# Smaller first piece of the share rows, six pieces instead of five, and earlier transposes of the last group but one

## What was changed

The pieces are bounded by `SHARE_AT`: piece 0 has one group, piece 1 three, and pieces 2 to 5 four each, in the same two buffers. Piece q is turned after chunk q - 1's build and split ahead of chunk q + 1's `me`, as before. At the end of the pass, the transposes of group 18 (`turn(NGI - 2, 0)`) are issued after the first third of the last group's `spread`, and no longer after all of it.

```diff
@@ -78,6 +78,8 @@
 PIECE = 4 * GI
 NPIECE = ITEMS // PIECE
 PG = PIECE // GI
+SHARE_AT = (0, 1, 4, 8, 12, 16, NGI)
+NSHARE = len(SHARE_AT) - 1
 HOT_I0 = 9
 HOT_G = NG - 1
 HOT = 20
@@ -138,7 +140,7 @@
         self.l_in = [Signal(ctx.enter_context(nc.semaphore(f"l_in{n}"))) for n in range(2)]
         self.m_in = [Signal(ctx.enter_context(nc.semaphore(f"m_in{n}"))) for n in range(2)]
         self.share_turned, self.share_split = signal("share_turned"), signal("share_split")
-        self.share_in = [Signal(ctx.enter_context(nc.semaphore(f"share_in{n}"))) for n in range(NPIECE)]
+        self.share_in = [Signal(ctx.enter_context(nc.semaphore(f"share_in{n}"))) for n in range(NSHARE)]
         self.me_made, self.bank_built, self.bank_read = signal("me_made"), signal("bank_built"), signal("bank_read")
         self.mixed, self.merged_up, self.merge_turned, self.merge_out = (
             signal(n) for n in ("mixed", "merged_up", "merge_turned", "merge_out"))
@@ -1304,7 +1306,8 @@
         sum_in0, sum_scanned0, sum_turned0, sum_made0, sum_kept0, sum_back0 = (
             t.at for t in (self.sum_in, self.sum_scanned, self.sum_turned, self.sum_made, self.sum_kept, self.sum_back))
         stored_shares = self.loaded.at
-        share_in0, share_turned0, share_split0 = self.share_in[0].at, self.share_turned.at, self.share_split.at
+        share_in0, share_turned0, share_split0 = [s.at for s in self.share_in], self.share_turned.at, self.share_split.at
+        groups = lambda q: SHARE_AT[q + 1] - SHARE_AT[q]
         with nc.Block() as block:
             @block.sync
             def _(sp):
@@ -1331,8 +1334,9 @@
 
                 def split_shares(q):
                     dve.wait_ge(self.share_turned.sem, share_turned0 + q + 1)
-                    self.split(lambda ins: self.link(dve, ins), ps[:, t_at(q):t_at(q) + PIECE],
-                               [self.e3[:, n, q * PIECE:(q + 1) * PIECE] for n in range(PARTS)], self.share_rest[:])
+                    n_items = groups(q) * GI
+                    self.split(lambda ins: self.link(dve, ins), ps[:, t_at(q):t_at(q) + n_items],
+                               [self.e3[:, n, SHARE_AT[q] * GI:SHARE_AT[q + 1] * GI] for n in range(PARTS)], self.share_rest[:, 0:n_items])
                     dve.sem_inc(self.share_split.sem, 1)
 
                 def merge(g):
@@ -1369,7 +1373,7 @@
                 split_shares(0)
                 for ch in range(NCH):
                     s = ch % 2
-                    if 1 < ch <= NPIECE:
+                    if 1 < ch <= NSHARE:
                         split_shares(ch - 1)
                     dve.wait_ge(self.m_in[s].sem, m0[s] + 16 * (ch // 2 + 1))
                     if ch >= 2:
@@ -1414,10 +1418,10 @@
             @block.tensor
             def _(pe):
                 def turn_shares(q):
-                    pe.wait_ge(self.share_in[q].sem, share_in0 + 16 * PG)
+                    pe.wait_ge(self.share_in[q].sem, share_in0[q] + 16 * groups(q))
                     if q >= 2:
                         pe.wait_ge(self.share_split.sem, share_split0 + q - 1)
-                    for j in range(PG):
+                    for j in range(groups(q)):
                         at = t_at(q) + j * GI
                         last = nc.tensor.transpose(ps[:, at:at + GI], self.share_rows[:, q % 2, j, :], self.ident[0:GI, 0:GI])
                     last.then_inc(self.share_turned.sem, 1)
@@ -1438,7 +1442,7 @@
                                     last = nc.tensor.matmul(ps[:, at:at + HIREL], lo_hot[:, s, item, :], me[:, s, part, item // 2, :, item % 2],
                                                             start=part == 0, stop=part == PARTS - 1)
                             last.then_inc(self.bank_built.sem, 1)
-                        if ch < NPIECE - 1:
+                        if ch < NSHARE - 1:
                             turn_shares(ch + 1)
                         if done and c == CPG - 1:
                             turn(*done)
@@ -1476,19 +1480,21 @@
                     build(g, g % 2, (g - 1, (g - 1) % 2) if g else None, (g - 2, g % 2) if g >= 2 else None)
                 for c in range(CPG):
                     spread(NGI - 1, 1, c)
-                turn(NGI - 2, 0)
+                    if c == 0:
+                        turn(NGI - 2, 0)
                 turn(NGI - 1, 1)
 
             @block.gpsimd
             def _(pool):
                 pool.wait_ge(self.loaded.sem, stored_shares)
-                for g in range(NGI):
-                    q, j = g // PG, g % PG
-                    if q >= 2 and j == 0:
+                for q in range(NSHARE):
+                    if q >= 2:
                         pool.wait_ge(self.share_turned.sem, share_turned0 + q - 1)
-                    nc.gpsimd.indirect_dma_start(
-                        out=self.share_rows[:, q % 2, j, :], out_offset=None, in_=shares,
-                        in_offset=bass.IndirectOffsetOnAxis(ap=self.tile_i[:, g:g + 1], axis=0)).then_inc(self.share_in[q].sem, 16)
+                    for j in range(groups(q)):
+                        g = SHARE_AT[q] + j
+                        nc.gpsimd.indirect_dma_start(
+                            out=self.share_rows[:, q % 2, j, :], out_offset=None, in_=shares,
+                            in_offset=bass.IndirectOffsetOnAxis(ap=self.tile_i[:, g:g + 1], axis=0)).then_inc(self.share_in[q].sem, 16)
                 if sums is not None:
                     pool.wait_ge(self.sum_kept.sem, sum_kept0 + 16)
                     for i in range(NT):
@@ -1513,10 +1519,10 @@
             self.sum_made.up()
             self.sum_kept.up(16)
             self.sum_back.up(16 * NT)
-        self.share_turned.up(NPIECE)
-        self.share_split.up(NPIECE)
-        for q in range(NPIECE):
-            self.share_in[q].up(16 * PG)
+        self.share_turned.up(NSHARE)
+        self.share_split.up(NSHARE)
+        for q in range(NSHARE):
+            self.share_in[q].up(16 * groups(q))
         self.me_made.up(NCH)
         self.bank_built.up(NGI * BPG)
         self.bank_read.up(BPC + NGI * BPG)
```

## What the kernel has to compute

```
# layer 1 (one sum pass; weights are edge_weight)
msgs = ego_embeddings[src] * adj_vals[:, None]
lap = segment_sum(msgs, dst, N)
# layer 2 (three rounds, one sum pass each; weights are the softmax shares)
e = leaky_relu(concatenate([z_src, z_dst, t], 1) @ Wa_l)[:, 0]
ex = exp(e - m[dst]);  denom = segment_sum(ex, dst, N)
z_neighbor = segment_sum(z_src * (ex / denom[dst])[:, None], dst, N)
h = relu(z_i + z_neighbor)
```

## The kernel as it stood

| what | value |
|---|---|
| median of three executions | 5270.24 us |
| the profiled execution's own time | 5268.7 us |
| its span | 5266.9 us |
| TensorE matmul / VectorE / ScalarE / GpSimd busy | 3324.1 / 3567.6 / 1232.2 / 2169.3 us |
| `build` matmuls, line 1438 | 28800, 783.1 us busy, idle before them 52.0 us |
| `spread` matmuls, line 1454 | 3000, 646.0 us busy, idle before them 3.8 us |
| `me` products, line 1378 | 720, 820.9 us busy, mean 1197 ns, idle before them 631.8 us |
| share gathers, line 1489 | 60 in layer 2 and 20 in layer 1 |

### Profiler output for the unedited kernel

One profiled execution on the slowest core, in us unless ns is written; L12 is line 12 of the kernel. 1 busy time (PEld: TensorE's weight loads), 2 busy tenths in 40 slices (PEclk: granted clock), 3 DMA queues, 4 the chain that ended last, 5 costly groups with the idle time before them and its releaser, 6 DMA issues. The chain is left out here.

```text
span 5266.9 us, 121026 instructions
## 1 busy us (share of the span) xinstructions
PE 3324.1 (63%) x44777; PEld 2779.8 (53%) x44778; DVE 3567.6 (68%) x7913; ACT 1232.2 (23%) x1847; POOL 2169.3 (41%) x2082
## 2 busy tenths in 40 slices
PE   0554444333499746699766997769963666019991
PEld 0343333322399722599625996249963555018881
DVE  3479998873655359755497554975543999458885
ACT  0111111112266410366303663026630000000000
POOL 0677777761111110411204111131114777777772
PEclk9765555557799879799897998879985555559995
DMA  3458888880377529677496774977753777444441
GB/s 67 103 155 258 258 253 279 260 258 13 126 282 283 183 74 263 219 283 282 165 269 223 277 281 164 254 221 276 283 179 91 220 223 216 137 127 126 123 117 46
DMA packets 475102, 1042.52 MB, mean 198 GB/s; under 512 B 79929, under 2 KB 261647, under 8 KB 443800
## 3 DMA queue, kind: packets, MB, share of 16 engines
q1 hardware_dynamic: 390488, 885.19, 51.9%
q0 software_dynamic: 66368, 119.17, 9.1%
q10 hardware_dynamic: 17856, 32.51, 1.6%
HBM read 816.33 MB, written 225.20 MB: 198 GB/s over the span
## 5 line engine op out<-in xcount | busy, mean ns | idle before, releaser
L731 POOL DMA_INDIRECT rows<-table,idx_now x1568 | 1575.4, 1005 | 520.6 <-issue 454.1
L1378 DVE TENSOR_TENSOR me<-hi_hot,e 128x2000 bf16<-128x2000 bf16 x720 | 820.9, 1197 | 631.8 <-DMA hi_hot<-m_d 520.4
L1406 ACT COPY mix<-ps 128x500 f32<-128x500 f32 x960 | 950.9, 1154 | 711.8 <-PE ps L1438 710.3
L1438 PEld LDWEIGHTS ps<-me,lo_hot 128*128 128x128 bf16 x28800 | 776.6, 96 | 81.4 <-DVE me L1378 47.4
L1438 PE MATMUL ps<-me,lo_hot 128*128 128x50 bf16 x28800 | 783.1, 186 | 52.0 <-DVE me L1378 44.1
L1454 PE MATMUL ps<-mix,y 128*128 128x240 f32 x3000 | 646.0, 370 | 3.8 <-issue 3.8
L1454 PEld LDWEIGHTS ps<-mix,y 128*128 128x128 f32 x3000 | 557.4, 190 | 38.2 <-issue 4.8
L1501 POOL DMA_INDIRECT agg<-by_item,to_node x120 | 159.4, 1328 | 909.4 <-ACT by_item L1395 872.1
L1061 DVE TENSOR_SCALAR lo_hot<-iota_l,lo_s 128x128 bf16<-128x128 bf16 x2400 | 411.3, 286 | 0.0
L1207 PE MATMUL ps<-ident,rows 128*128 128x128 f32 x784 | 201.5, 408 | 325.2 <-DMA rows<-table,idx_now 324.9
L1849 DVE SCALAR_TENSOR_TENSOR prod<-hi_b,hi_p,ps 96x784 bf16<-96x784 bf16 x384 | 391.7, 1020 | 6.8 <-DMA hi_b<-hi_d 4.6
(11 more groups left out here) (406 smaller groups left out, 4670.1 us busy)
## 6 DMA issues: line engine op xcount, KB each, us to landing
lo_hot<-l_d SPq DMA_DIRECT2D x240, 1280.0 KB
hi_hot<-m_d SPq DMA_DIRECT2D x240, 500.0 KB
l_d<-lo_hot SPq DMA_DIRECT2D x120, 640.0 KB
lo_b<-lo_d SPq DMA_DIRECT2D x192, 392.0 KB, 6.2
hi_b<-hi_d SPq DMA_DIRECT2D x192, 294.0 KB, 5.1
scan_d<-back SPq DMA_DIRECT2D x196, 256.0 KB, 3.7
ahead<-rows ACTq DMA_DIRECT2D x124, 256.0 KB
early<-ahead SPq DMA_DIRECT2D x124, 256.0 KB
```

Of the source, the lines that this page charges most:

```text
L731: nc.gpsimd.indirect_dma_start(out=self.rows[:, t, :], out_offset=None, in_=table, in_offset=bass.IndirectOffsetOnAxis(ap=self.idx_now[:, ...
L1378: last = v.tensor_tensor(me[:, s, n], hi_hot[:, s], self.e3[:, n, ch * CI:(ch + 1) * CI].rearrange("p (n t) -> p n t", t=2).unsqueeze(2).t ...
L1406: nc.scalar.copy(mix[:, g % 2, :, :, b * BI:(b + 1) * BI].rearrange("p h r i -> p i h r"), ps[:, at:at + BI * HIREL].rearrange("p (i h r) ...
L1438: last = nc.tensor.matmul(ps[:, at:at + HIREL], lo_hot[:, s, item, :], me[:, s, part, item // 2, :, item % 2], start=part == 0, stop=part ...
```

## Forecast, written ahead of the run

The prediction took each sum pass's start to be bound by an unhidden serial chain, with TensorE setting the later pace. Starts 20 us plus ends 4 us made 24 us less, giving 5246 us, range 5236 to 5262.

## On the chip

New time over old: 0.9959, so close to no change.

| | before | after |
|---|---|---|
| median of the executions | 5272.56 us (9) | 5255.57 us (9) |
| the profiled execution's own time | 5268.7 us | 5255.57 us |
| its span | 5266.9 us | 5253.8 us |
| TensorE matmul / VectorE / ScalarE / GpSimd busy | 3324.1 / 3567.6 / 1232.2 / 2169.3 us | 3336.8 / 3570.2 / 1233.4 / 2174.5 us |

The ratio is 0.9959, with a 95% interval of 0.9948 to 0.9969; of 5272.56 us that is 21.6 us less (16.3 to 27.4). One of the nine executions took 6508.78 us, at a granted TensorE clock of 0.544 of full speed instead of the 0.775 to 0.778 of the others, and is left out of the ratio; the other eight took 5245.55 to 5259.26 us.

The account below looks back on a forecast made before the run.

Parts of the forecast that it names:

- The first product about 6 us earlier: Start of each sum pass: three fewer gathers save 3.8 us, transposes 0.8, a shorter split 1.0 to 2.3; together about 6.
- Layer 2, 5.5 us, because VectorE's segment totals bound the start: Layer 2 pass start: segment totals occupy VectorE, leaving room for 3.2 of the gathers' 3.8 us; gain about 5.5 us.
- 5 us of each start kept: Sum passes: gathers for later pieces can land late, so 5 us of each start's gain stays, 20 us in all.
- The sixth split fits ahead of chunk 6's product: Added split, about 3.1 us of VectorE ahead of chunk 6, should fit: TensorE sets the pace, VectorE waits at chunk 7.
- Later gathers landing late: Later pieces of each pass: their gathers can land a microsecond or two after TensorE asks for them.
- The strongest way against the forecast: TensorE's waits for later pieces and the sixth split return some 3 us a pass; starts gain 4; 8 us left, 5262 us.
- The end, 1 us a pass: Pass end: early transposes clear two scatters before the last, adding about 0.4 us to the spread; gain about 1 us, 4 in all.

## Looking back

### Why the prediction held, and which terms were mis-sized

**The main cause.** The serial start of the four sum passes got shorter, and most of that stayed to the end: the first product came 9.77 us after the pass's first gather instead of 15.26, and the last load 4.7 us earlier. With the smaller first piece alone, and the end of the pass as before, the kernel's ratio was 0.9964 (0.9949 to 0.9979), 19 us less; with both parts 0.9959 (0.9948 to 0.9969), 21.6 us less. In the profiles the four passes took 4 x 432.66 us before and 4 x 426.68 us after, 23.9 us less: 18.9 us up to the last load, which the shorter start gave, and 5.1 us behind it, which the early transposes gave.

**The total.** 5246 us with a range of 5236 to 5262 was forecast, and 5255.57 us was the median. The sum of the terms, 24 us, is what the passes show, 23.9 us, but its closeness is luck: the starts were to give 20 us and gave 18.9, the ends were to give 4 and gave 5.1, and the two misses cancel. The median stands 17 us under that of before, the ratio over all executions says 21.6. What blurs it lies outside the passes: all the rest of the span took 3536.3, 3547.1, 3537.0, 3546.6, 3543.0 and 3550.2 us in six profiles (the kernel before, the kernel after, the smaller first piece alone, the early transposes alone, a first piece of two groups, the sixth piece split four chunks later), 14 us apart in code that all six share. The profile of before happened to be the shortest. A forecast that subtracts a sum from a single median cannot be nearer than that. Three executions of the kernel before gave a median of 5270.24 us, nine gave 5272.56, and another nineteen 5273.46.

**The first product about 6 us earlier.** This held, with its parts shifted. In layer 1, counted from the first gather, it came 6.35 us earlier (15.33 to 8.98). The transposes started 4.25 us earlier, where 3.8 were expected for three gathers, as the first gather also landed 0.4 us faster (6.85 us after its start) than the fourth had before (7.24); their own time fell from 1.06 to 0.46 us, 0.6 and not 0.8; the split fell from 3.1 to 1.6 us, in the range of 1.0 to 2.3 saved. A quarter of the columns takes about half of the time: the cast from `share_rest`, in SBUF, took 0.41 us for 480 columns and 0.22 for 120, the one from PSUM 0.66 and 0.28. The Trainium skill, "VectorE: DVE Perf Modes", section "The TRN2 errata — SBUF-src ops pay a fixed extra latency per instruction", says that VectorE instructions that read SBUF are slowed by a fixed cost each and not by a factor. The trace agrees that a large part is fixed: the 360 columns more cost 0.19 us, which leaves 0.16 of the 0.22 us that do not depend on the width (an estimate from the two casts).

**Layer 2, 5.5 us, because VectorE's segment totals bound the start.** This step was mis-sized both ways. The room was counted from the end of the totals to the start of the transposes, 3.2 us in the first round. But VectorE is needed only for the split, behind the transposes, and had waited 4.29 us ahead of it:

```profile
2159.74 0.66 DVE L801 CAST e<-ps 128x480 bf16<-128x480 f32 x1 [4.29 <-PE ps L1422]
```

So in the other two rounds the first product came 6.1 and 6.0 us earlier. In the second round the totals, which end 7.7 us after the first gather, did bind: the gather had landed after 5.63 us, the transposes began at 6.35, right behind TensorE's last matmul of the totals, and the split at 7.60, right behind VectorE's. In the first round the first product came only 3.5 us earlier, since the gather landed late: its transposes began 9.45 us after the gather's start, against 6.35 to 7.19 in the other passes. The prediction had no term for how much one small gather's landing varies.

**5 us of each start kept.** 4.7 us a pass were kept of 5.5 us on average (the last load came at 395.56 instead of 400.27 us, the first product at 9.77 instead of 15.26). One part of the difference was overlooked: with a sixth piece, four transposes now stand behind chunk 4's build, where TensorE is busy without a break.

```profile
1425.32 3.21 PE L1442 MATMUL ps<-me,lo_hot 128*128 128x50 bf16 x120
1428.38 0.61 PE L1426 MATMUL ps<-ident,share_rows 120*128 120x120 f32 x4
1428.82 3.41 PE L1458 MATMUL ps<-mix,x 128*128 128x240 f32 x16
```

From that build's start to the spread behind it are 3.50 us; before, without transposes there, they were 3.05 us (1430.44 to 1433.49). That is 0.45 us. The remaining 0.3 us fits TensorE's clock and its halts, and no run isolates it. In the windows view (its third column from the right is the granted clock, the next one the DMA share), busy time and granted clock of TensorE in the layer 1 pass, first the kernel before:

```profile
1416.00:1420.00 4.00, 2.85 (x112) 2.73 (x108) 3.64 (x7) 3.44 (x4) 3.08 (x4) 1.00 1.00 359
```

and the kernel after:

```profile
1412.00:1416.00 4.00, 1.51 (x39) 1.17 (x35) 3.74 (x5) 2.60 (x3) 3.08 (x3) 0.91 1.03 372
1416.00:1420.00 4.00, 3.79 (x91) 3.79 (x92) 3.64 (x7) 2.17 (x2) 3.08 (x4) 0.50 0.99 364
1420.00:1424.00 4.00, 4.00 (x48) 3.89 (x46) 3.93 (x6) 2.26 (x3) 1.31 (x1) 0.74 0.68 189
```

TensorE was busy for 1.51 us from 1412 to 1416, the granted clock fell from 2.4 to 1.2 GHz, and the build that stood there, chunk 3's, took longer than chunk 4's:

```profile
1416.21 5.18 PE L1442 MATMUL ps<-me,lo_hot 128*128 128x50 bf16 x120 [1.32 <-DVE me L1382]
```

That is 5.18 instead of 3.21 us, and chunk 3 is already next to the stretch where TensorE sets the pace. It is so in layer 1 alone: in the three rounds of layer 2, slow builds without a halt (4.4 to 5.2 us) stand on chunks 0 and 2, where TensorE waits for VectorE anyway, before the change and after it. How much of the 2.0 us reaches the end is not shown. Nor do these rows show what makes the clock fall: before the change TensorE was busy for only 0.81 us from 1412 to 1416, and the next build, from 1415.60, ran at the full clock and took 3.21 us.

**The sixth split fits ahead of chunk 6's product.** It held. With that piece turned and split four chunks later, a pass took 426.63 us instead of 426.68. From the first product to the last load it took 385.50 us instead of 385.59, without the second round of layer 2, in which both kernels have a halt of TensorE of over 2 us. So the split costs a few tenths at most.

**Later gathers landing late.** The strongest way against the forecast, 3 us a pass given back, did not come about: between the first product and the last load TensorE waited 1.3 us a pass for share gathers before and 1.4 us after. But the mechanism is real: with pieces of 2, 2, 4, 4, 4, 4 groups the first product was 1.8 us later and the pass 2.85 us longer, and these waits were 3.6 us a pass. How long a gather takes to land goes with the bulk loads beside it. The first four gathers of each pass landed in 6.9 us (median) before and 7.2 us after, with a DMA share of 0.90 to 1.04 in layer 1. The ninth to twelfth gathers of layer 1 before, issued when the first loads were over and the DMA share was 0.13 to 0.17, landed in 2.5 to 3.6 us. The Trainium skill, "DMA: Bandwidth & Descriptors", section "Anatomy of one DMA — SWDGE (gpsimd) path", gives a fixed cost of about 2 us for one such transfer. The quiet gathers are near it; beside the bulk loads the measured time is over three times that, and it decides.

**The end, 1 us a pass.** Between the last load and the last scatter, 1.26 us a pass were gained in the whole change and 1.28 us with the early transposes alone: group 18's two scatters leave the queue ahead of the last ones. In layer 1 the last scatter started 2.51 us after the start of its copy instead of 3.98, which is 1.5 us, and the transposes put inside the spread took 0.2 of them back, where 0.4 were expected. With the early transposes alone the kernel's ratio was 0.9995 (0.9984 to 1.0006), too near to 1 for the whole time to show them.

### What to carry to other kernels

Where a stage opens with a serial chain and a pipeline follows, make the first piece as small as the pipeline can feed on, and take each saved link by its row; the added piece costs its own work (here 0.45 us of transposes) where the engine that sets the pace is already busy. The last queue of a stage deserves the same look: take work of earlier groups out of it while another engine is still busy. Effects of 1 us a stage in 5 ms are read from the timeline of the stage, from its first instruction to its last, not from the total, whose untouched parts differ by 14 us between profiles.

### What the runs showed that was not expected

- A gather of 120 rows, the only one that the first transposes wait for, let them begin 6.35 to 9.45 us after its start in the four passes of the kernel after, and 9.41 us in one pass with the smaller first piece alone. The same program differs by 3 us from pass to pass.
- TensorE halts in the middle of a build or a spread with all its inputs there, for 0.3 to 3.1 us, before the change as well as after it: halts of over 0.3 us sum to 2.9 us a pass before and 3.1 us after. The largest in the kernel after is in the second round of layer 2:

```profile
2846.67 0.21 PE L1442 MATMUL ps<-me,lo_hot 128*128 128x50 bf16 x2 [2.16 <-issue]
```

  The profile names no releaser, but the DMA records of the same traces point to one. The page lists a queue that carries the program's instructions:

```profile
q8 instruction: 300, 4.92, 0.4%
```

  Its packets are of 16384 bytes and start mostly some 6.5 us apart in the passes. All 91 halts of over 0.3 us inside builds and spreads, in the six profiles, end 1.2 to 1.6 us after the end of one of these packets; of a sample of other matmuls in the middle of builds, 4% start 1.1 to 1.7 us after one. Ahead of the halt above, two packets started 10.1 us apart (2834.08 and 2844.18). So TensorE most likely waited there for its next instructions. The halts also recur at the same place of the program: in layer 1 all six profiles have one among the last matmuls of the builds of chunks 33 and 58.
